# Local attention stage: score and value matmuls issued in two halves, with half a projection of q or k between them

### What is the reference?

```python
def attn_layer(x, Wqkv, qs, ksc, Wo):          # 16 heads of 64, windows of 32 tokens
    q, k, v = split(x @ Wqkv)                   # heads in front
    q = l2norm(q) * qs;  k = l2norm(k) * ksc
    q = q * cos * scale + rotate_half(q) * sin * scale
    k = k * cos / scale + rotate_half(k) * sin / scale
    # each window of 32 queries sees its own window of keys and the one before
    sim = einsum('bhwie,bhwje->bhwij', bq, bk2) * 8.0     # 32 x 64 scores
    attn = softmax(where(mask, -max, sim))
    out = einsum('bhwij,bhwje->bhwie', attn, bv2)
    return out @ Wo

for i in range(6):
    x = attn_layer(shift_tokens(x), ...) + x
    x = ffn_layer(shift_tokens(x), ...) + x     # layer norm, a * gelu(gate), W2
```

### What was edited?

Both runs of 128 small matmuls are cut in two runs of 64. The second half of q's projection (`project(0, 0)`, which signals `q_proj`) moves between the two halves of the values, the second half of k's (`project(1, 0)`, which signals `k_proj`) behind the second half of the scores, and the first half `project(1, 1)` between the halves of the scores. The values now begin with the last four pairs of heads. A matmul of one column into the values' bank, ahead of them, is gone. The waits keep their values.

```diff
+                def attend(first):
+                    for i in range(first, first + 4):
+                        for j in range(WPT):
+                            for odd in range(2):
...
+                    return last
+
+                def scores(first):
...
+                    for i in range(first, first + 4):
...
+                    return last
+
                 if on(n, 0):
                     pe.wait_ge(wq_loaded, 16 * (l + 1))
                     wait(pe, x_done, 2 * (n - 15))
                     wait(pe, qT_read, 2 * n - 1)
                     project(0, 1)
-                    wait(pe, qT_read, 2 * n)
-                    project(0, 0).then_inc(q_proj, 1)
                 if on(n, 3):
...
                     pe.wait_ge(pT_read, 2 * (n - 1))
                     pe.wait_ge(v_copied, 96 * (n - 1))
                     wait(pe, v_passed, 32 * (n - 2))
-                    mm(bank[:, 4, 0:1], ident[:, :], mean[:, :], start=True, stop=True)
-                    for i in range(8):
...
-                    last.then_inc(pv_ready, 1)
+                    attend(4)
+                if on(n, 0):
+                    wait(pe, qT_read, 2 * n)
+                    project(0, 0).then_inc(q_proj, 1)
+                if on(n, 2):
+                    attend(0).then_inc(pv_ready, 1)
...
                     for odd in range(2):
                         mm(bank[:, 4 + odd, :], select[:, 1 if ts else 0, :], pattern8[:, :, :], start=True, stop=True)
-                    for i in range(8):
...
-                    last.then_inc(s_ready, 1)
+                    scores(0)
                 if on(n, 0):
                     pe.wait_ge(wk_loaded, 16 * (l + 1))
+                    project(1, 1)
+                if on(n, 1):
+                    scores(4).then_inc(s_ready, 1)
+                if on(n, 0):
                     wait(pe, xm_ready, 2 * (n - 1))
-                    project(1, 0)
-                    project(1, 1).then_inc(k_proj, 1)
+                    project(1, 0).then_inc(k_proj, 1)
```

More of the change, by code:

```diff
@@ L1063, in it @@
                 pairs = lambda v: v.rearrange("p (k h) d -> p k h d", h=2)
+                def attend(first):
+                    for i in range(first, first + 4):
+                        for j in range(WPT):
+                            for odd in range(2):
+                                r = DH * odd
+                                last = mm(bank[W * j:W * j + W, 4 + odd, DH * i:DH * i + DH], probT[r:r + DH, i, W * j:W * j + W],
+                                          vv[r:r + DH, t % 2, j, i, :], start=True, stop=True)
+                    return last
+                def scores(first):
+                    ts = at(t, l, 1)[0]
+                    k5 = kT[:, ts % 2].rearrange("p k (w c) -> p k w c", c=W)
+                    for i in range(first, first + 4):
+                        for j in range(WPT):
+                            for odd in range(2):
+                                r = DH * odd
+                                keys = k5[r:r + DH, i, j:j + 2] if j % 2 else k5[r:r + DH, i, j + 1:j - 1 if j else None:-1]
+                                last = mm(bank[W * j:W * j + W, 4 + odd, 2 * W * i:2 * W * i + 2 * W],
+                                          qT[r:r + DH, i, W * j:W * j + W], keys,
+                                          start=False, stop=True, skip_group_check=True)
+                    return last
                 if on(n, 0):
@@ L1135, in it @@
                         mm(bank[:, 4 + odd, :], select[:, 1 if ts else 0, :], pattern8[:, :, :], start=True, stop=True)
-                    k5 = kT[:, ts % 2].rearrange("p k (w c) -> p k w c", c=W)
-                    for i in range(8):
[L1138 to L1144, removed]
-                    last.then_inc(s_ready, 1)
+                    scores(0)
                 if on(n, 0):
                     pe.wait_ge(wk_loaded, 16 * (l + 1))
+                    project(1, 1)
+                if on(n, 1):
+                    scores(4).then_inc(s_ready, 1)
+                if on(n, 0):
                     wait(pe, xm_ready, 2 * (n - 1))
-                    project(1, 0)
-                    project(1, 1).then_inc(k_proj, 1)
+                    project(1, 0).then_inc(k_proj, 1)
                 if on(n, 3):
```

### What does the profiler show before the change?

The page is one execution under the profiler, slowest core; times in us unless marked ns, Lnnn a source line. Parts: engine busy times, 40 slices in busy tenths (PEclk is TensorE's granted clock), DMA queues, the critical chain, the costliest instruction groups (busy, mean ns, idle before and its releaser), DMA issues. The chain is left out here.

```text
span 2463.5 us, 85734 instructions
## 1 busy us (share of the span) xinstructions
PE 2239.0 (91%) x36660; PEld 1443.7 (59%) x36660; DVE 2055.1 (83%) x2724; ACT 1697.7 (69%) x3578; POOL 976.6 (40%) x562
## 2 busy tenths in 40 slices
PE   3699999997699999999999999999999999999994
PEld 2233333332367667677667677777677666677663
DVE  7588777766688888888888898988888888888984
ACT  1245667675477777777777777777777777787773
POOL 2500101000454554554455554554554555455440
PEclk8699999998799999999999999999999999999996
DMA  4500303010011112111211112111121111211110
GB/s 118 60 1 8 36 4 39 2 39 6 18 33 33 29 49 58 28 33 32 54 50 32 28 32 61 45 33 31 30 66 39 30 31 41 60 35 33 28 32 22
DMA packets 69752, 88.75 MB, mean 36 GB/s; under 512 B 23118, under 2 KB 38556, under 8 KB 69356
## 3 DMA queue, kind: packets, MB, share of 16 engines
q1 hardware_dynamic: 63238, 73.44, 12.0%
q0 software_dynamic: 5056, 8.65, 2.7%
q10 hardware_dynamic: 1080, 1.18, 0.4%
HBM read 28.48 MB, written 4.39 MB: 13 GB/s over the span
## 5 line engine op out<-in xcount | busy, mean ns | idle before, releaser
L702 POOL TENSOR_TENSOR arena<-arena 128x1024 f32<-128x1024 f32 x192 | 495.3, 2580 | 228.4 <-ACT arena L784 228.4
L756 ACT ACTIVATE arena<-bank 128x512 f32<-128x512 f32 (+3 forms) x640 | 317.8, 551 | 219.0 <-PE bank L953 126.0
L809 ACT ACTIVATE arena<-bank 128x512 f32<-128x512 f32 x768 | 419.0, 602 | 43.0 <-PE bank L1037 42.8
L1037 PEld LDWEIGHTS bank<-ident,arena 128*128 128x128 f32 x3072 | 338.7, 142 | 178.0 <-issue 113.9
L719 POOL TENSOR_TENSOR arena<-arena 128x1024 f32<-128x1024 f32 x96 | 182.4, 1900 | 628.6 <-ACT arena L784 628.6
L1037 PE MATMUL bank<-ident,arena 128*128 128x128 f32 x3072 | 416.7, 278 | 12.7 <-DVE arena L1398 8.4
L1264 DVE TENSOR_REDUCE arena<-bank 128x1 f32<-128x1024 f32 (+7 forms) x384 | 335.6, 908 | 96.4 <-PE bank L934 54.1
L784 ACT ACTIVATE arena<-bank 128x1024 f32<-128x1024 f32 x192 | 194.9, 1015 | 283.9 <-PE bank L1031 283.9
L1031 PE MATMUL bank<-wqk,arena 128*128 128x512 f32 x768 | 381.8, 620 | 4.9 <-issue 2.7
L1385 DVE TENSOR_REDUCE arena<-arena 128x16 f32<-128x1024 f32 x192 | 233.3, 1215 | 125.5 <-POOL arena L708 120.7
L1378 DVE TENSOR_TENSOR arena<-bank,arena 128x1024 f32<-128x1024 f32 x192 | 234.2, 1220 | 9.1 <-ACT arena L784 6.1
(11 more groups left out here) (157 smaller groups left out, 3529.5 us busy)
## 6 DMA issues: line engine op xcount, KB each, us to landing
arena<-arena SPq DMA_DIRECT2D x768, 64.0 KB, 2.0
arena<-qk_parts POOLq DMA_DIRECT2D x54, 128.0 KB, 9.2
wqk<-in_L_ffn_Wqkv SPq DMA_DIRECT2D x12, 512.0 KB, 3.8
qk_parts<-arena SPq DMA_DIRECT2D x24, 128.0 KB, 3.1
wv<-in_L_ffn_Wqkv SPq DMA_DIRECT2D x6, 512.0 KB, 4.1
wo<-in_L_ffn_Wo SPq DMA_DIRECT2D x6, 512.0 KB, 3.9
w<-in_L_ffn_W SPq DMA_DIRECT2D x6, 341.0 KB, 3.3
out<-x SPq DMA_DIRECT2D x1, 1024.0 KB, 5.1
```

Of the source, the lines that this page charges most:

```text
L702: gp.tensor_tensor(rots[:, s], raw_qk[:, s], tab(l, t, s, 1).to_broadcast([P, H, DH]), ALU.mult).then_inc(done, 1)
L756: act.activation(ring[:, u % 8, lo:QC], bank[:, 4 + u % 3, lo:QC], ACT.Exp, scale=SCALE1).then_inc(exp_done, 1)
L809: act.activation(dst, bank[:, src + b, :].rearrange("p (k t) -> p k t", k=4), ACT.Copy).then_inc(done, 1)
L1037: last = pe.transpose(bank[:, out + b, P * (i % 4):P * (i % 4) + P], src[:, i].rearrange("p h d -> p (h d)"), ident[:, :])
```

### What were the times without the change?

| | before |
|---|---|
| median of three runs | 2464.79 us |
| profiled execution, its own time | 2465.46 us |
| its span | 2463.5 us |
| TensorE matmul (PE) busy | 2239.0 us, 91% |
| TensorE weight load (PEld) busy | 1443.7 us, 59% |
| VectorE (DVE) busy | 2055.1 us, 83% |
| ScalarE (ACT) busy | 1697.7 us, 69% |
| GpSimd (POOL) busy | 976.6 us, 40% |
| values, L1089, 12288 matmuls 64x64 | 150.9 us busy, 39.2 us idle before them, to "issue" |
| projections of q and k, L1031, 768 records | 381.8 us busy |
| sum of squares, VectorE L1385 | 233.3 us busy, 125.5 us idle before it, most to GpSimd L708 |

### What was expected?

TensorE's step of about 18.5 us was taken as the bound, then the loop through q's copy at 19.1 us: plus 0.6 us over 96 tiles, 58 us, taken as 50, giving 2515 us, range 2440 to 2545 us.

### What happened to the run time?

The kernel now needs 2.8% more time.

The changed kernel takes 2535.21 us (2532.14 to 2537.26, four runs) against 2465.66 us of the kernel before beside it; the ratio is 1.0284, 95% interval 1.0269 to 1.0298. The profiled execution has a span of 2533.1 us.

The account below looks back on a forecast made before the run.

Parts of the forecast that it names:

- a loop through q's copy: Local stage: q's copy, GpSimd's products, VectorE's sum of squares, exponential, ScalarE's copies, q's copy again; 17.98 us against TensorE's 18.5 us.
- 0.5 us to spare: Room claimed per step in the loop through q's copy: 17.98 us a turn against a step of about 18.5 us.
- q's copy would start 1.1 us later: ScalarE's copy of q, behind half the values and a projection, would start near 1511.5 and not 1510.39 us.
- 0.75 and 0.98: Times in us taken for half of the small value matmuls and for one projection, both ahead of q's copy.
- the loop would become 19.1 us: Loop through q's copy against a step of 18.5 us: plus 0.6 us over 96 tiles, plus 58 us.
- TensorE would stand idle for about 0.5 us before the first values: TensorE, ahead of the first value half: about 0.5 us idle, eating most of what the pauses gave.
- the pauses for issue would mostly go: TensorE's pauses in the small value matmuls, 37.7 us in 32 times: halves with a projection between should remove most.
- hidden room would absorb a part, 58 us cut to 50: Hidden room in ScalarE's or VectorE's order may absorb some of the delay, so 50 us was taken.
- the one-column matmul was worth up to 20 us: TensorE, ahead of the values: removing this matmul gives 0.21 us a step, at most 20 us over 96 tiles.
- the other side: Rival: loop has more room, pauses (45 us) and one-column matmul (20 us) go, half arrives, 2430 us; faster 0.22.
- scores which end 1 us later do no harm: Scores ending 1 us later should be harmless, since VectorE comes to them 1.3 us after they end.

### Why was the prediction right?

The forecast was slower, 2515 us in 2440 to 2545 us; measured are 2535.2 us, a loss of 69.5 us where 50 had been forecast. The main cause of the measured outcome is the one it named: q's second projection, which releases ScalarE's copy of q, was put behind half of the values, and these wait for the turned probabilities. With that projection alone back in front of all values (which also makes these one run again), and everything else left as changed, the kernel took 2468.6 us: 66.6 of the 69.5 us lost are gone. With the values in one run too, but the same projection behind all of them, it took 2641.2 us. So the place of the projection decides, and not the cut.

- **That a loop through q's copy ran nearly as tight as TensorE.** Right. The loop goes from ScalarE's copy of q over GpSimd, VectorE and ScalarE back to that copy. One turn was 17.98 us and the mean step 18.45 us. It was even tighter than it sounds: the shortest steps without a pause for issue (idle time of TensorE in which it waited for nothing that the profile shows) took 17.97 us, which is the loop. The "0.5 us to spare" are only a mean; most of them stand in the steps in which TensorE paused.
- **That q's copy would start 1.1 us later.** Too small. The copy starts 6.33 us after the exponential, before 4.90: 1.43 us later. Up to the turned probabilities all was as predicted (4.22 us after the exponential, 4.21 before). The half of the values then took 0.89 us and the projection behind it 1.06 us to the next matmul, where 0.75 and 0.98 had been taken from rows of uncut runs. The 0.75 was also reckoned too low from its own row: the values took 1.98 us with a pause of 0.26 us, and half of the rest is 0.86 us. Still, a group that stands alone between groups of another shape was dearer than its share of a long run: 128 small matmuls without a pause mostly took 1.41 us to the next matmul, so half of them 0.70 us, and 64 took 0.89 us here. Another 0.16 us stands before the half of the values (0.05) and between the second projection and the copy (0.11), for which the forecast had nothing.
- **That the loop would become 19.1 us.** It became 19.06, and that this agrees is luck, because a second error went the other way. GpSimd's product of q with the sines takes 2.39 us now and took 2.78 us before, when it began beside VectorE's product of k with its norms; shifted by a microsecond it runs beside other work. That gave 0.38 us back between q's copy and the sum of squares. The Trainium skill, GPSIMD Engine Reference, section Specifications, says that GpSimd shares its SBUF interfaces with VectorE and contends with VectorE's instructions that have two inputs from SBUF. The traces agree: the product by k's norms reads two operands from SBUF, and the operations that stand beside GpSimd's product now read one from a bank. From 700 to 2440 us of the kernel before, 92 such products on GpSimd touched none of VectorE's with both operands in SBUF and took 2.35 to 2.40 us; 39 overlapped one by 0.5 us and took 2.73 to 2.79 us. In the changed kernel none of 182 overlapped one, and all took 2.36 to 2.40 us.
- **That TensorE would stand idle for about 0.5 us before the first values.** Right, as an estimate: TensorE's weight load for the values waited 0.35 us for the copy, and about 0.13 us stand in front of the transposition of the layer norm's factor (it starts 1.11 us after the first projection, which is reckoned at the 0.98 us of an uncut one). That this wait is part of the loss was shown too: with the second copy of the turned probabilities right behind the first, so that it ended 0.4 us earlier, and that transposition behind the first half of the values, the kernel took 2486.5 us, 49 us less, and the only part of the loop that shrank was the one from the exponential to q's copy (6.33 to 5.89 us).
- **That the pauses for issue would mostly go.** Those in the values fell from 37.7 to 14.7 us. The rest was not in the sum, and it counts: a step with a pause of 0.56 us in the second half of the values took 19.57 us, beside steps of 19.05. So the mean step is 19.21 us where a turn of the loop takes 19.06.
- **That hidden room would absorb a part, 58 us cut to 50.** Wrong; this is the step that failed. The mean step grew by 0.76 us, 73 us over 96 tiles, and no room was found. The loop in the forecast was 0.6 us above the step; it measured 0.61 us, and the pauses that were left put 0.15 us on top.
- **That the one-column matmul was worth up to 20 us on the other side.** Wrong. With it taken out alone the kernel before took 2473.5 us, a ratio of 1.0018 to the kernel with it. The shortest steps without a pause still took 17.99 us, and the pauses in the scores doubled from 7.8 to 15.6 us.
- **That scores which end 1 us later do no harm.** Not quite. With the scores and k's projection uncut again the changed kernel took 2525.7 us, 9.5 us less, and VectorE's maxima waited 2.1 us for the scores in 4 steps, where they waited 11.2 us in 26 steps with the cut. The step read for the forecast had 1.3 us to spare; other steps had less. This is a likely second and small cause of the loss. The 9.5 us, 7 us by the ratios, are barely clear of the noise, and they don't add to the rest: with the scores still cut and q's projection first, only 2.9 us of the loss were left.

TensorE's matmul rows were 91% busy before and after, and it was not the engine that set the shortest steps. The Trainium skill, Perfetto Trace Analysis, section Identifying the Most-Contended Engine, calls the matmul busy share a poor measure of how close a kernel is to the roofline, because pipelined matmuls look smaller in the trace. As far as it goes for this case, the runs agree that the share says little: without the one-column matmul the kernel stood at 91% too and was no faster, and with q's projection behind all values the rows were busy for 2350.0 us, 111 us more than before, for almost the same matmuls.

### What carries over to other kernels?

Before work is put in front of a signal, follow the signal round until it comes back: the sum of the stretches of that loop, against the step, is the room there is. Here it was 0.5 us and the delay was 1.4 us. Taking work off the engine with the highest busy share paid nothing here, as steps without pauses already ran at the loop's pace. Its pauses did cost: the mean step lay about 0.5 us above the loop, by estimate 45 us over 96 tiles. No run here got them back, because each kernel that filled the pauses made something else later. To break up a long run of small instructions, take work that nobody waits for, and look whether it was covering another wait where it stood.

### What was not expected of the hardware?

- Cut runs cost more than their share: in gap-free steps, scores with k's projection took 3.59 us interleaved (1535.35 to 1538.94) and mostly 3.23 us uncut (1518.75 to 1521.98 in the kernel before). A projection between small matmuls took 1.06 us to the next matmul, two back to back 1.80 us.
- The pauses for issue come late in a run of 128 small matmuls, after 81 to 127 of them, and last up to 2 us; in runs of 64 with large matmuls between there is less of them (14.7 us in 1720 us in the values of the changed kernel, 9.3 us with a value projection between). Their cause was not tried. When TensorE was given less other work, they grew in the scores (7.8 to 15.6 us); why is open.
- GpSimd's product of 128x1024 took 2.37 to 2.39 us or about 2.78 us, by what VectorE did beside it, and up to 3.07 us where the two overlapped by 0.8 us; as a mean 2589 ns before and 2375 ns now, from 900 to 2200 us.
